# State-space layer: input projection eighteen tiles ahead of the scan, norms inside the running sequence, gate halves ahead of sums 2 and 4

## The diff under test

The projection is now 18 tiles ahead of the scan: two tiles of the second sequence are projected between the first sequence's norms and its first sum, and every later tile inside a step, none by itself. The norms of the next sequence move from the closing step (tile 15) to the step of tile 14, the last partial sums of u @ Wx.T to that of tile 13; the loads of B's and C's rows are issued in the closing step as buffers come free, in another order. Half of the next input x is loaded after the first gate half of the last tile that uses it, the other after the second. The convolution's weights travel with wx. The gate's products go ahead of sum 2 (first four k) and sum 4 (the others).

```diff
@@ schedule
+            for s in range(2):
+                step(s, None, PAIRS, 1, ahead=True)
+            def sequence(b, ahead, ahead_last):
+                def lead(pair, more):
+                    return pair + LEAD if more else None          # LEAD = PAIRS + 1
+                with eng.Fori(0, PAIRS - 2) as i:
                     for s in range(2):
-                        step(s, PAIRS * b + i, PAIRS * b + i + lead if both else None, b, nxt=True)
-                step(0, last, last + lead if both else None, b, nxt=True)
-                if both:
-                    step(1, None, last + lead, b + 1, early=True)
-                step(1, last, None, b, nxt=both, close=both)
+                        step(s, PAIRS * b + i, lead(PAIRS * b + i, ahead), b, nxt=True)
+                pair = PAIRS * b + PAIRS - 2
+                step(0, pair, lead(pair, ahead), b, nxt=True)
+                step(1, pair, lead(pair, ahead), b, nxt=True, last_x=ahead)
+                step(0, pair + 1, lead(pair + 1, ahead_last), b, nxt=True, norm=ahead)
+                step(1, pair + 1, lead(pair + 1, ahead_last), b, nxt=ahead, close=True)
+            with eng.Fori(0, BATCH - 2) as b:
+                sequence(b, True, True)
+            sequence(BATCH - 2, True, False)
+            sequence(BATCH - 1, False, False)
@@ sync (loads)
+            def next_xln(b, half):
+                sp.wait_ge((gh_mm, g_mm)[half], DT * b)
+                load_xln(b, half)
...
+                step(0, pair, more, 0 if ahead_last else None, DT - 2)
+                if ahead_last:
+                    next_xln(b + 2, 0)
+                    next_xln(b + 2, 1)
+                step(1, pair, more, 1 if ahead_last else None, DT - 1)
...
+                if ahead:
+                    store_bc(b + 1)
+                scanned(0, pair, 0 if ahead else None)
+                if ahead_last:
+                    projected(0, pair + LEAD)
+                if ahead:
+                    sp.wait_ge(bc_st, 16 * (b + 3))
+                    for j in range(4):
+                        load_b(b + 1, j)
+                    for j in range(2):
+                        load_c(b + 1, j)
+                if ahead_last:
+                    next_weights(0, pair + LEAD, 2)
+                if ahead:
+                    for j in range(4, NG):
+                        load_b(b + 1, j)
+                    for j in range(2, NG):
+                        load_c(b + 1, j)
+                step(1, pair, more, 3 if ahead_last else None, 1 if ahead else None)
@@ tensor
-            G_AT = {5: (0, 1, 2), 6: (3, 4, 5), 7: (6, 7)}
+            G_AT = {2: range(KH // 2), 4: range(KH // 2, KH)}
...
+                    if norm and j == 6:
+                        mean_square(b + 1)
                     add_group(q, j)
...
+                if norm and pi is not None:
+                    pe.wait_ge(xn_ok, b + 2)
+                    clear_x(True)
                 if pi is not None:
                     x_product(s, pi)
+                if last_x:
+                    clear_x(False).then_inc(x_mm, 1)
+                if norm:
+                    pe.wait_ge(rs_ok, b + 2)
                 turn_back(q, nxt)
@@ scalar
                 exps(q, s, 6)
                 if pi is not None:
                     silu_u(s, pi)
                     nc.scalar.preload_act_table_set(LOG_EXP)
+                if norm:
+                    act.wait_ge(un_ok, DT * (b + 1) + DT + (2 if pi is not None else 1))
                     square(b + 1)
+                exps(q, s, 7)
+                if norm:
                     inverse_root(b + 1)
...
                     exps(q + 1, 1 - s, 0)
                     exps(q + 1, 1 - s, 1)
+                if norm:
+                    high_dt(b + 1)
@@ vector (after the groups 2 to 7)
+                if norm:
+                    norm_x(b + 1)
                 if nxt:
                     begin(q + 1, 1 - s, b + 1 if close else b)
+                if norm:
+                    low_dt(b + 1)
```

More of the change, by code:

```diff
@@ L31 @@
 WU = KH * 2 * P
-WP = WU + XP + P
-PAR = N + TAPS + 3
-CONV_W, CONV_B, DT_B, D_SKIP = N, N + TAPS, N + TAPS + 1, N + TAPS + 2
+XC = XP + TAPS + 1
+CONV_W, CONV_B = XP, XP + TAPS
+WP = WU + XC + P
+PAR = N + 1
+D_SKIP = N
 NEG = -3.0e38
@@ L342, in mamba_phase @@
     PAIRS = DT // 2
+    LEAD = PAIRS + 1
     HR, DR = 4, 4
@@ L351, in mamba_phase @@
         w = m.sb("w", [P, 2, 2, WU], F32R)
-        wx = m.sb("wx", [P, 2, XP])
+        wx = m.sb("wx", [P, 2, XC])
         wdt = m.sb("wdt", [R + 1, 2, 2, P], F32R)
@@ L410, in mamba_phase @@
         g_mm = m.sem("g_mm")
+        gh_mm = m.sem("gh_mm")
         dt_mm = m.sem("dt_mm")
@@ L477, in load_w @@
                 sp.dma_start(w[:, s].bitcast(F32), one(scr["w"], dt)[:, :, 0:WU]).then_inc(w_ld[s], 16)
-                sp.dma_start(wx[:, s], one(io["wpack"], dt)[:, WU:WU + XP]).then_inc(w_ld[s], 16)
+                sp.dma_start(wx[:, s], one(io["wpack"], dt)[:, WU:WU + XC]).then_inc(w_ld[s], 16)
             def load_small(s, dt):
@@ L502, in load_u, with scanned @@
                 sp.dma_start(u[:, s], one(scr["u"], 2 * pair + s)).then_inc(u_ld[s], 16)
[L504 to L513, removed]
+            def scanned(s, ps, next_small):
+                sp.wait_ge(y_ok, 2 * ps + s + 2)
+                sp.sem_inc(sp_passed, 1)
+                if next_small is not None:
+                    load_small(s, next_small)
+                    load_u(s, ps + 1)
+                sp.dma_start(one(scr["y"], 2 * ps + s), y[:, s]).then_inc(y_st[s], 16)
@@ new lines, in projected, with next_weights, step @@
+            def projected(s, pi):
+                sp.wait_ge(un_ok, 2 * pi + s + 2)
+                sp.dma_start(one(scr["u"], 2 * pi + s), u_new[:, s]).then_inc(u_st[s], 16)
+                sp.wait_ge(gn_ok, 2 * pi + s + 2)
+                sp.dma_start(one(scr["g"], 2 * pi + s), g_new[:]).then_inc(g_st, 16)
+            def next_weights(s, pi, dt):
+                sp.wait_ge(w_used, 2 * pi + s + 3)
+                sp.sem_inc(sp_passed, 1)
+                load_w(s, dt)
+            def step(s, ps, pi, next_w, next_small):
+                scanned(s, ps, next_small)
@@ L514, in step @@
                 if pi is not None:
[L515 to L518, removed]
+                    projected(s, pi)
                     if next_w is not None:
-                        sp.wait_ge(w_used, 2 * pi + s + 3)
-                        sp.sem_inc(sp_passed, 1)
-                        load_w(s, next_w)
@@ L524, in between, with store_bc @@
[L524 to L528, removed]
+                        next_weights(s, pi, next_w)
+            def store_bc(b):
                 sp.wait_ge(xn_ok, b + 1)
                 sp.dma_start(one(scr["bc"], b), xn[R:XP, :]).then_inc(bc_st, 16)
[L533 to L551, removed]
@@ new lines, in load_b, with load_c @@
+            def load_b(b, j, again=True):
+                if again:
+                    sp.wait_ge(db_ok, NG * (DT * b - 1) + j + 1)
+                    sp.sem_inc(sp_passed, 1)
+                broadcast(b_all, b_ld, 0, b, j)
+            def load_c(b, j, again=True):
+                if again:
+                    if j in SB:
+                        sp.wait_ge(hc_pool, len(SB) * (DT * b - 1) + nth[j] + 1)
+                    else:
+                        sp.wait_ge(hc_ok, ND * (DT * b - 1) + nth[j] + 1)
+                    sp.sem_inc(sp_passed, 1)
+                broadcast(c_all, c_ld, N, b, j)
@@ L553, in _, with broadcast @@
+            def broadcast(all_, ld, first, b, j):
+                src = one(scr["bc"], b)[first + G * j:first + G * j + G, :]
+                sp.dma_start(all_[:, G * j:G * j + G, :].rearrange("p n l -> p (n l)"),
+                             src.rearrange("(o n) l -> o (n l)", o=1).partition_broadcast(P)
+                             .rearrange("p o n -> p (o n)")).then_inc(ld[j], 16)
             sp.wait_ge(zeroed, 1)
@@ L573, in alone @@
                     load_wf(1 - s, i + 1 + s)
-                step(s, None, i, None, None, False)
-                load_par(s, i + 1)
+                projected(s, i)
             with sp.Fori(0, PAIRS - 2) as i:
@@ L582, in _ @@
             store_w(1, PAIRS - 1)
-            step(0, None, PAIRS - 1, None, None, False)
+            projected(0, PAIRS - 1)
             for s in range(2):
@@ L587, in _ @@
             load_u(0, 0)
-            step(1, None, PAIRS - 1, None, None, False)
-            sp.wait_ge(x_mm, 1)
+            next_xln(1, 0)
+            next_xln(1, 1)
+            projected(1, PAIRS - 1)
             load_small(1, 1)
             load_u(1, 0)
-            between(0, again=False, next_xln=1)
+            store_bc(0)
+            next_weights(0, PAIRS - 1, 0)
+            sp.wait_ge(bc_st, 32)
+            for j in range(NG):
+                load_b(0, j, again=False)
+                load_c(0, j, again=False)
+                if j == 1:
```

(127 more changed lines are left out.)

23 lines of the change are left out of this document (7 added, 16 removed).

## What the kernel has to compute

```python
proj = hidden_states @ W_in.T                    # (512, 1024) @ (1024, 4096)
u, gate = jnp.split(proj, 2, axis=-1)
u = silu(causal_conv4(u, conv_w) + conv_b)
dt, Bm, Cm = jnp.split(u @ Wx.T, [R, R + N], -1) # over all 2048 channels
dt, Bm, Cm = rmsnorm(dt), rmsnorm(Bm), rmsnorm(Cm)
delta = softplus(dt @ Wdt.T + dt_bias)
def step(state, xs):                             # along the 512 tokens
    d_t, B_t, C_t, u_t = xs
    state = exp(d_t[..., None] * A) * state + (d_t * u_t)[..., None] * B_t[:, None, :]
    return state, jnp.einsum('bdn,bn->bd', state, C_t)
y = (ys + u * D_param) * silu(gate)
return y @ W_out.T
```

## Baseline

| | |
|---|---|
| time, median of 3 runs | 5552.0 us (5549.16 to 5554.48) |
| profiled execution | 5544.31 us, span 5542.2 us |
| mean granted clock of TensorE | 0.878 |
| busy TensorE / VectorE / ScalarE / GpSimd | 4476.4 / 4195.5 / 2597.1 / 3481.1 us |
| GpSimd: products with B (L630) | 2403.1 us, 1024 of 2380 ns |
| VectorE: scans (L981), both forms | 1460.3 + 863.1 us, 1024 in all |
| TensorE: sums (L696) / projection into its bank (L680) | 1350.0 / 1470.7 us |

### Its profile

The page is one execution under the profiler, slowest core; times in us unless marked ns, Lnnn a source line. Parts: engine busy times, 40 slices in busy tenths (PEclk is TensorE's granted clock), DMA queues, the critical chain, the costliest instruction groups (busy, mean ns, idle before and its releaser), DMA issues. The chain is left out here.

```text
span 5542.2 us, 71015 instructions
## 1 busy us (share of the span) xinstructions
PE 4476.4 (81%) x21544; PEld 3597.0 (65%) x21544; DVE 4195.5 (76%) x3508; ACT 2597.1 (47%) x4600; POOL 3481.1 (63%) x1572
## 2 busy tenths in 40 slices
PE   8795887788688688868868886885554799998999
PEld 4474675667566566757656665664444688886777
DVE  7635997999799799979979998997997333334444
ACT  1244665666566566556656655664444211112221
POOL 1005997999799799979979987997998000000000
PEclk9997888988788788878878887887666999999999
DMA  9995334333533533343353334333001554542211
GB/s 289 341 320 198 116 119 161 122 118 119 185 118 118 186 116 119 116 166 118 118 186 118 118 130 167 118 119 108 25 22 40 172 142 144 150 137 89 72 71 61
DMA packets 421542, 755.48 MB, mean 136 GB/s; under 512 B 57361, under 2 KB 273329, under 8 KB 382274
## 3 DMA queue, kind: packets, MB, share of 16 engines
q1 hardware_dynamic: 412290, 721.48, 38.3%
q0 software_dynamic: 4608, 16.78, 0.9%
q10 hardware_dynamic: 4608, 16.78, 0.7%
HBM read 535.25 MB, written 219.69 MB: 136 GB/s over the span
## 5 line engine op out<-in xcount | busy, mean ns | idle before, releaser
L630 POOL TENSOR_TENSOR ssm_db<-ssm_du,ssm_b_all 128x1024 f32<-128x1024 f32 x1024 | 2403.1, 2380 | 176.6 <-DVE ssm_h L981 76.8
L696 PE MATMUL ssm_p_y<-ssm_ident,ssm_h 128*128 128x128 f32 x8192 | 1350.0, 328 | 759.8 <-POOL ssm_h L637 705.1
L696 PEld LDWEIGHTS ssm_p_y<-ssm_ident,ssm_h 128*128 128x128 f32 x8192 | 1205.0, 173 | 917.6 <-POOL ssm_h L637 788.6
L981 DVE TENSOR_TENSOR_SCAN ssm_da<-ssm_da,ssm_db 128x1024 f32<-128x1024 f32 x640 | 1460.3, 2282 | 118.0 <-ACT ssm_da L821 68.6
L680 PE MATMUL ssm_p_in<-ssm_xln,ssm_w 128*128 128x512 f32 x5592 | 1470.7, 413 | 83.3 <-DMA ssm_wx<-in_wpack 38.4
L821 ACT ACTIVATE ssm_da<-ssm_delta,ssm_par 128x511 f32<-128x511 f32 x2048 | 1327.2, 679 | 0.0
L680 PEld LDWEIGHTS ssm_p_in<-ssm_xln,ssm_w 128*128 128x128 f32 x5592 | 1059.4, 196 | 331.6 <-issue 83.0
L637 POOL TENSOR_TENSOR ssm_h<-ssm_h,ssm_c_all 128x1024 f32<-128x1024 f32 x384 | 902.0, 2365 | 179.0 <-DVE ssm_h L981 177.5
L981 DVE TENSOR_TENSOR_SCAN ssm_h<-ssm_da,ssm_db 128x1024 f32<-128x1024 f32 x384 | 863.1, 2275 | 50.7 <-ACT ssm_da L821 31.3
L991 DVE TENSOR_TENSOR ssm_h<-ssm_da,ssm_c_all 128x1024 f32<-128x1024 f32 x640 | 783.4, 1224 | 97.0 <-PE ssm_p_y L696 75.6
L1148 PE MATMUL out_p_o<-out_wo_hl,out_y_hl 128*128 128x512 f32 x3072 | 707.9, 393 | 46.2 <-DVE out_wo_hl L1219 36.1
(11 more groups left out here) (129 smaller groups left out, 3323.9 us busy)
## 6 DMA issues: line engine op xcount, KB each, us to landing
ssm_w<-w_scratch SPq DMA_DIRECT2D x112, 2048.0 KB, 8.1
xln_scratch<-emb_xhl SPq DMA_DIRECT2D x32, 1024.0 KB, 8.6
ssm_xln<-xln_scratch SPq DMA_DIRECT2D x16, 2048.0 KB, 12.3
w_scratch<-ssm_w SPq DMA_DIRECT2D x16, 2048.0 KB
u_scratch<-ssm_u_new SPq DMA_DIRECT2D x128, 256.0 KB, 3.2
g_scratch<-ssm_g_new SPq DMA_DIRECT2D x128, 256.0 KB, 3.5
ssm_u<-u_scratch SPq DMA_DIRECT2D x128, 256.0 KB, 2.9
ssm_b_all<-bc_scratch SPq DMA_DIRECT2D x64, 512.0 KB, 8.4
```

The costliest lines, as they stand in the source:

```text
L630: pool.tensor_tensor(db[:, j % DR], du[:, s:s + 1, :].to_broadcast([P, G, L]), b_all[:, G * j:G * j + G, :], ALU.mult).then_inc(db_ok, 1)
L696: mm = pe.matmul(p_y[:, at], h[:, j % HR, n_, at], ident[:], is_transpose=True, start=(j == 0 and n_ == 0 and t == 0), stop=(j == NG - 1 a ...
L981: dve.tensor_tensor_scan(at.rearrange("p n l -> p (n l)"), da[:, j % 2].rearrange("p n l -> p (n l)"), db[:, j % DR].rearrange("p n l -> p ...
```

## Measured

New time over old: 0.9603, so faster.

The changed kernel takes 5329.9 us (median of 4 runs, 5325.45 to 5334.77) against 5550.6 us: ratio 0.9603, 95% interval 0.9586 to 0.9619, or 220.7 us saved. The prediction was 5410 us with 5350 to 5490: the right side, too small, and outside the range.

A forecast was written before the change was run, and what follows sets the result against it. GpSimd and VectorE, 98 to 99% busy, were taken to share the limit. From 5552 us, minus 161 at sequence ends, plus 15 at the start, gate halves zero: about 5406, stated as 5410 us, range 5350 to 5490.

The forecast's parts named there:

- Of 37 us lost at a sequence's end 23 come back, 7 x 23 = 161 us.: At seven sequence ends, GpSimd loses 37 us each; spreading projection, norms and loads returns 23 us each, 161 us in all.
- the 14 us that I kept: Loss left per sequence end: some 8 us VectorE waiting for the norm, 3 to 6 for late halves of x.
- The gate halves: zero, a few tenths of a microsecond per step either way.: In each step on TensorE, moving the gate's products ahead of sums 2 and 4 was taken as zero.
- The gate halves fill a gap of 3.44 us.: On TensorE, the gate's products would fill the 3.44 us in which it awaits GpSimd's product.
- Slower by 2 us a step, because twelve products at the low clock delay sums 2 to 4.: Strongest way to slower: VectorE loses 2 us in each of 112 steps, 224 us, about 5630 us; chance of slower 0.10.
- The start costs 15 us.: Before the first sum, two more projected tiles take 25 us of TensorE, partly hidden in GpSimd's idle time; 15 us charged.

## Review

### Why the prediction was right in direction and too small

The main cause: the chain of the norms (mean square, inverse root, B, C and dt, then delta) stood inside the closing step, where each link waited behind that step's own groups, and GpSimd and VectorE, the engines that limit the scan, stood still. Moving it one step earlier is worth about 98 us of the 220: with the norms and the row loads put back into the closing step the kernel took 5453.8 us, with only the old order of the row loads 5355.7 us, and as changed 5329.9 us. Most of the 98 us lie where the norms were put: the interval that holds them takes 49.5 us with the norms in the closing step, and GpSimd stands still for 19.89 of them; it takes 32.1 with the norms one step earlier. The whole, each kernel against the one above it:

| kernel | us | step |
|---|---|---|
| before, measured beside these kernels | 5549.4 | |
| gate halves ahead of sums 2 and 4 | 5488.9 | -61 |
| and the projection 18 tiles ahead, norms and rows still in the closing step | 5453.8 | -35 |
| and the norms one step earlier | 5355.7 | -98 |
| and the new order of the row loads | 5329.9 | -26 |

The third of these kernels keeps the gate's old places in the closing step, holds back a product there and loads the next weights later, so the 35 and the 98 are not parted exactly: some microseconds may lie one line off. The parts depend on each other: the gate's places alone save 61 us in the old kernel, but the changed kernel loses only 38 us without them.

- **Of 37 us lost at a sequence's end 23 come back, 7 x 23 = 161 us.** The total is nearly right, and partly by luck: 35.5 us an end became 12.0 at six ends, and the last one fell from 36.6 to 2.5 us, 175 us together. Of the 14 us that I kept, 8 were for the norm ahead of VectorE's next scan and up to 6 for x loaded just ahead of its use. Measured, VectorE waited 3.60 us for the norm, and that interval is 4.6 us longer than an ordinary one. For the second half of x TensorE waited 1.25 us. The larger part of what stays, some 7 us, is one that I did not name: the small weights of the next step are loaded behind the rows, TensorE waits 4.63 us for them and VectorE 5.10 us for the sum behind.

```profile
896.96 0.75 DVE L1031 SCALAR_TENSOR_TENSOR ssm_xn<-ssm_p_x,ssm_rms_w,ssm_soft 96x512 f32<-96x512 f32 x1 [3.60 <-ACT ssm_soft L913]
```

- **The gate halves: zero, a few tenths of a microsecond per step either way.** This is the step that failed. Moving the gate's products alone saves 61 us in the old kernel, and putting them back alone costs the changed kernel 38 us; of the 40 us between the two profiled scans 26 lie in the plain steps, and most of the rest comes from x, whose load is released by the first gate half (TensorE waited 35.8 us for x in all, against 15.2). The few tenths were right in size, 27.87 us a step to 27.41, but they had a sign, and it could be read: in 330 us of ordinary steps before, VectorE waited 2.6 us for TensorE's sums and 2.5 us at y, the scan's output, 5.1 us in 12 steps or 0.43 us a step. After, it waits 0.2 us for them. (Who waited for whom: us in total, times, longest; two lines from before, one from after.)

```profile
DVE ssm_h L991 <- PE ssm_p_y L696: 2.6, 6, 0.6
DVE ssm_y L1045 <- PE ssm_p_dt L708: 2.5, 3, 1.3
```

```profile
DVE ssm_h L1019 <- PE ssm_p_y L731: 0.2, 1, 0.2
```

TensorE was late at the end of the step, though it idled 3.44 us earlier in the same step. 0.43 us over about 105 steps is 45 us.

- **The gate halves fill a gap of 3.44 us.** They do not: they wait for the convolution's taps, and in 330 us of ordinary steps TensorE idles as long as before (56.2 us, before 54.0). Ahead of the sums it waited 51.6 us for GpSimd before; now it waits 45.2 us for the taps, ahead of the gate's products, and 4.6 us ahead of the sums.

```profile
PE ssm_p_y L696 <- POOL ssm_h L637: 51.6, 24, 5.0
```

```profile
PE ssm_p_in L713 <- DVE ssm_conv L998: 45.2, 12, 4.1
PE ssm_p_y L731 <- POOL ssm_h L672: 4.6, 12, 0.4
```

What the place changes is which work comes right behind the gap, at the low clock, and that no gate products stand ahead of the last sums and y. A kernel with the second half ahead of sum 7 took 5321.6 us, not to be told from the changed one (ratios to before 0.9593 and 0.9603, intervals that overlap), and its sum 7 waited 0.42 us for GpSimd: the first half's place is enough, and my later theory, that products ahead of the last sums delay the next step, was wrong for twelve products.

- **Slower by 2 us a step, because twelve products at the low clock delay sums 2 to 4.** The twelve products did begin at the low level: 4.61 us, with a granted clock of 0.62 over them. But the sums behind them then run at the high one: sixteen transposes in 1.91 us at a granted clock of 1.00, where before eight had taken 1.97 at 0.50. The granted clock of an ordinary stretch rose from 0.89 to 0.94, and fell to 0.88 when the gate's products alone were put back. Whether the earlier sums or the higher clock under them shortens the step, no run parts.
- **The start costs 15 us.** It cost 4: the first step grew from 49.3 to 53.4 us. Before, TensorE waited 38.4 us there for the first weights of the second sequence, and that time took nearly all of the two extra tiles; after, it waits 15.4 us for weights there.

So the sum was 161 + 0 - 15 = 146 us, and measured by the same terms it is about 175 + 46 - 4 = 217 us in the scan. More than half of the miss is the term that was set to zero.

### What to carry to other kernels

When two engines limit a loop, look in an ordinary stretch for who still makes them wait, and divide by the steps: a few tenths of a microsecond have a sign, and over a hundred steps they are a term of the sum. An engine that idles early in a step and is late at its end may have its work in the wrong order. Here the products that nobody awaits were put right behind the idle stretch, in place of sums that others await; the idle time stayed, the lateness went, and the granted clock rose from 0.89 to 0.94. A load that is released by such work moves with it: with the gate late, the next x came late. A chain of small dependent operations between two phases belongs into a step before the boundary, where it hides behind full work; that was worth far more here than taking the separate projection away or loading the rows in another order.

### What the hardware showed that I had not expected

The subtraction that makes the low part of dt (64 x 512, two SBUF operands) takes 673 to 683 ns before, where GpSimd is idle beside it. In the changed kernel it runs beside GpSimd's products (GpSimd, then VectorE):

```profile
903.98 2.41 POOL L665 TENSOR_TENSOR ssm_db<-ssm_du,ssm_b_all 128x1024 f32<-128x1024 f32 x1 [1.10 <-DVE ssm_da L1009]
905.08 1.86 DVE L1037 TENSOR_TENSOR ssm_dt_hl<-ssm_xn,ssm_dt_hl 64x512 fp32r<-64x512 f32 x1
```

It takes 1.86 us and ends 0.55 us after GpSimd's product (906.94 against 906.39); the seven in the running scan take 1854 to 2702 ns, and the longest, beside a longer run of GpSimd's products, ends 0.54 us after that run (3607.81 against 3607.27). The scans and the products with C, which read one operand from PSUM, keep their 2281 and 1224 ns beside the same GpSimd work. The Trainium skill, "SBUF — State Buffer", section "Who interferes with whom", says that a VectorE instruction with two SBUF inputs contends with a GpSimd instruction that reads SBUF, and calls the contention an exclusive lock. The traces agree: the subtraction ends about its own length after GpSimd's product. The cost is about 1.2 us a sequence, small here, and it hits only the one operation that the change moved beside the scan.

TensorE's granted clock went with the order of its work: 0.88 and 0.89 with the gate late, 0.94 with it early, with about the same busy time in the stretch (273.8 to 276.8 of 330 us) and the gap still there. Behind the gap the clock stood at 0.50 for 5.6 us and more with the sums first, and at 0.62 over 4.4 us with the gate's products first.
